# One core, graph network kernel: a new tail in which the Chebyshev terms of x1 come from row-tiled matmuls

### Which function is being tuned?

```python
# x (64,128,64), adj (64,128,128) sparse with a diagonal; gamma = 10, centers = 0.1 * arange(150)
e_k = exp(-10.0 * (adj[..., None] - centers) ** 2)
h   = softplus(e_k @ W1 + b1) - log(2)
w_l = softplus(h @ W2 + b2) - log(2)              # (64,128,128,64)
x1  = layernorm(x + sum(x[:, :, None, :] * w_l, axis=2))

d = sum(adj, -1) ** -0.5
L = eye - d[:, :, None] * adj * d[:, None, :]
T = [eye, L, 2 L L - eye, 2 L T2 - L]
out = layernorm(x1 + sum_k(T[k] @ x1 @ weight[k]) + bias)
```

### What does the change do?

The adjacency columns LT are divided by the degrees in place, by GpSimd, in two halves during the main loop; the degrees are made in two halves for that. The 9 logs go from the loop's end into the tail, one per group of graphs, out of PR into a buffer; fold becomes 8 matmuls against a stacked identity, which also adds the two halves. All four x1 @ weight terms of a group come from 8 matmuls of 64 rows and 256 columns (weigh), which use the upper and lower half of TensorE's rows in turn; ScalarE copies them out in two halves (copy_terms), and VectorE adds them to the adjacency products instead of the division by degrees. Of the last steps, by_degree and the final scaling go to GpSimd for most groups. The second last unit's layer 2 writes to another PSUM buffer. The verdict is read within the last group, the branch comes after the tail, and the general path, if taken, runs the tail again.

```diff
-DEG0 = 17
-DEG1 = UNITS - 5
+DEG_STEPS = [(17, 27), (29, UNITS - 5)]
+DEG_TAKEN = [27, UNITS - 4]
...
-        QF = Z0[:, :].rearrange("p (b a c) -> p b a c", b=GR, a=2)
-        QT = Z1[:, 0:512].rearrange("p (b i) -> p b i", b=GR // 2)
-        Q3 = Z1[:, 512:1024].rearrange("p (b c) -> p b c", b=GR)
-        Q2 = Z2[:, 0:512].rearrange("p (b c) -> p b c", b=GR)
-        Q1 = Z2[:, 512:1024].rearrange("p (b c) -> p b c", b=GR)
-        QO = PM[:, :].rearrange("p (b c) -> p b c", b=GR)
+        QF = PM[:, :].rearrange("p (b c) -> p b c", b=GR)
+        QT = PTPf[:, :].rearrange("p (b i) -> p b i", b=GR // 2)
+        QU = Z1[:, :].rearrange("p (k s m) -> p s k m", k=2, s=2)
+        P2, P1, P0 = (z.rearrange("p (b c) -> p b c", b=GR) for z in (Z0[:, 0:512], Z0[:, 512:1024], Z2[:, 0:512]))
...
-            def exp_z2(q, k, wait=True):
+            def exp_z2(q, k, wait=True, z=Z2):
                 act.wait_ge(S["s_z2"], q + 1)
                 if wait:
                     act.wait_ge(S["s_p"], q - 1)
-                nc.scalar.activation(y[:, k, :], Z2[:, :], ACT.Exp).then_inc(S["s_y"], 1)
+                nc.scalar.activation(y[:, k, :], z[:, :], ACT.Exp).then_inc(S["s_y"], 1)
...
-            def logs(n):
-                first, size = SETS[n]
-                act.wait_ge(S["s_dz"], DZ_SET[n])
-                nc.scalar.activation(PR[:, first:first + size, :], PR[:, first:first + size, :], ACT.Ln)\
-                    .then_inc(S["s_lnp"], 1)
             for k in range(2):
                 q = UNITS - 2 + k
                 exp_rbf(q, k)
                 exp_z1(q - 1, 1 - k)
                 exp_z2(q - 3, 1 - k)
                 ln_z1(q - 1, 1 - k)
-                logs(2 * k)
-                logs(2 * k + 1)
             exp_z1(UNITS - 1, 1)
             exp_z2(UNITS - 3, 1)
             ln_z1(UNITS - 1, 1)
-            logs(4)
-            exp_z2(UNITS - 2, 0)
...
+            exp_z2(UNITS - 2, 0, z=Z0)
             exp_z2(UNITS - 1, 1)
-            logs(6)
-            logs(7)
-            act.wait_ge(S["s_d"], 1)
-            nc.scalar.activation(lnd[:, :], deg[:, :], ACT.Ln).then_inc(S["s_di"], 1)
-            act.wait_ge(S["s_di"], 1)
-            nc.scalar.activation(dinv[:, :], lnd[:, :], ACT.Exp, scale=-0.5).then_inc(S["s_di"], 1)
-            logs(8)
-            act.wait_ge(S["s_fl"], 1)
-            general = act.value_load(flag[0:1, 0:1])
-            with act.If(general != 0):
...
+            verdict = []
+            def tail(T, function, first=False):
+                def logs(g):
+                    if g >= LOGBUFS:
+                        act.wait_ge(S["fold"], T["fold"] + g - LOGBUFS + 1)
+                    nc.scalar.activation(LB[:, g % LOGBUFS, :, :], PRODUCTS[:, :, GR * g:GR * g + GR], function)\
+                        .then_inc(S["log"], 1)
+                def copy_x1t(g):
+                    act.wait_ge(S["xt"], T["xt"] + g + 1)
+                    if g >= 2:
+                        act.wait_ge(S["u"], T["u"] + 2 * g - 2)
+                    nc.scalar.activation(x1t[:, g % 2, :, :], QT, ACT.Copy).then_inc(S["xte"], 1)
+                def copy_terms(k):
+                    g = k // 2
+                    act.wait_ge(S["u"], T["u"] + k + 1)
+                    if g >= len(US):
+                        act.wait_ge(S["xc2"], T["xc2"] + g - len(US) + 1)
+                    half = US[g % len(US)][:, HG * (k % 2):HG * (k % 2) + HG, :, :]
+                    nc.scalar.activation(half.rearrange("p (s k) w c -> p s k (w c)", k=2), QU, ACT.Copy)\
+                        .then_inc(S["uc"], 1)
...
+                for g in range(2):
+                    logs(g)
+                if first:
+                    degree_roots()
+                squares1(0)
+                root1(0)
+                logs(2)
+                squares1(1)
+                copy_x1t(0)
+                root1(1)
+                copy_terms(0)
+                copy_terms(1)
+                logs(3)
+                squares1(2)
+                copy_x1t(1)
+                root1(2)
+                logs(4)
+                for g in range(GROUPS):
+                    if first and g == GROUPS - 1:
+                        act.wait_ge(S["s_fl"], 1)
+                        verdict.append(act.value_load(flag[0:1, 0:1]))
+                    if g >= 2:
+                        root2(g - 2)
+                    if g + 1 < GROUPS:
+                        copy_terms(2 * g + 2)
+                    if g + 3 < GROUPS:
+                        squares1(g + 3)
+                    if g + 3 < GROUPS:
+                        root1(g + 3)
+                    if g + 1 < GROUPS:
+                        copy_terms(2 * g + 3)
+                    if g + 5 < GROUPS:
+                        logs(g + 5)
+                    if g >= 1:
+                        squares2(g - 1)
+                    if g + 2 < GROUPS:
+                        copy_x1t(g + 2)
+                root2(GROUPS - 2)
+                squares2(GROUPS - 1)
+                root2(GROUPS - 1)
+                squares2(GROUPS)
+                root2(GROUPS)
...
+            def degree_roots():
+                act.wait_ge(S["s_d"], 2)
+                nc.scalar.activation(lnd[:, :], deg[:, :], ACT.Ln).then_inc(S["s_di"], 1)
+                act.wait_ge(S["s_di"], 1)
+                nc.scalar.activation(dinv[:, :], lnd[:, :], ACT.Exp, scale=-0.5).then_inc(S["s_di"], 1)
+            act.wait_ge(S["s_p"], UNITS)
+            tail(FAST, ACT.Ln, first=True)
+            with act.If(verdict[0] != 0):
+                act.wait_ge(S["fin"], len(PIECES))
                 with act.Fori(0, OCTETS * GBLK * GSTEPS) as m:
...
-                pe.wait_ge(S["s_y"], q)
+                z = Z2
+                if q == UNITS - 2:
+                    z = Z0
+                    pe.wait_ge(S["s_e"], UNITS)
+                else:
+                    pe.wait_ge(S["s_y"], min(q, UNITS - 2))
                 for c in range(2):
-                    mm(Z2[:, 512 * c:512 * c + 512], b2rows[:, :], ones3[:, :], stop=False)
+                    mm(z[:, 512 * c:512 * c + 512], b2rows[:, :], ones3[:, :], stop=False)
                 pe.wait_ge(S["s_h"], q + 1)
-                quarters(Z2, w2bd[0:64, 0:64], w2bd[64:128, 64:128], h[:, q % 2, :], start=False)\
+                quarters(z, w2bd[0:64, 0:64], w2bd[64:128, 64:128], h[:, q % 2, :], start=False)\
                     .then_inc(S["s_z2"], 1)
             def transpose_block(bk):
@@ -782,26 +832,137 @@
                         args(q + 1)
                 if q == 1:
                     select_rows(0)
-                if DEG0 <= q < DEG1:
-                    lo, hi = ((q + n - DEG0) * B // (DEG1 - DEG0) for n in range(2))
-                    last = row_degrees(lo, hi)
-                    if hi == B:
-                        last.then_inc(S["s_deg"], 1)
+                for part, (begin, end) in enumerate(DEG_STEPS):
+                    if begin <= q < end:
+                        if part and q == begin:
+                            pe.wait_ge(S["s_d"], part)
+                        lo, hi = (HB * part + (q + n - begin) * HB // (end - begin) for n in range(2))
+                        last = row_degrees(lo, hi)
+                        if q == end - 1:
+                            last.then_inc(S["s_deg"], 1)
                 if q == UNITS - 1:
                     transpose_roots()
             layer2(UNITS - 2)
+            pe.wait_ge(S["s_t"], UNITS)
+            keep_awake(3, Z1)
             layer2(UNITS - 1)
-            pe.wait_ge(S["s_chk"], 1)
-            pe.wait_ge(S["s_e"], UNITS)
-            mm(Z0[0:1, 0:1], flagc[:, 7:8], onec[:, :]).then_inc(S["s_flp"], 1)
-            pe.wait_ge(S["s_lnp"], len(SETS))
-            pe.wait_ge(S["s_wl2"], 1)
-            pe.wait_ge(S["s_fl"], 1)
-            general = pe.value_load(flag[0:1, 0:1])
-            with pe.If(general != 0):
+            def flag_sum():
+                pe.wait_ge(S["s_chk"], 1)
...
+            verdict = []
+            def tail(T, first=False):
+                def fold(g):
+                    pe.wait_ge(S["log"], T["log"] + g + 1)
+                    if g >= 1:
+                        pe.wait_ge(S["sf"], T["sf"] + g)
+                    for b in range(GR):
+                        last = mm(QF[:, b, :], LB[:, g % LOGBUFS, :, b], twice)
+                    last.then_inc(S["fold"], 1)
...
+                def weigh(k):
+                    g, pairs = k // 2, HG // 2
+                    pe.wait_ge(S["xte"], T["xte"] + g + 1)
+                    if k >= 1:
+                        pe.wait_ge(S["uc"], T["uc"] + k)
+                    for s in range(pairs):
+                        for a in range(2):
+                            rows = slice(64 * a, 64 * a + 64)
+                            last = mm(QU[:, s, a, :], x1t[rows, g % 2, pairs * (k % 2) + s, :],
+                                      wu[rows, :, :].rearrange("p w c -> p (w c)"))
```

(327 more changed lines are left out.)

332 lines of the change are left out of this document (101 added, 231 removed).

### Where does the old version spend its time?

How to read it: one execution, slowest core, us unless ns; L and a number is a source line. 1 busy time by engine, 2 the same in 40 slices (tenths; PEclk the granted TensorE clock), 3 DMA queues, 4 the chain that set the end, 5 groups by cost and what they waited for, 6 DMA issues and landing times.

```text
span 329.4 us, 5855 instructions
## 1 busy us (share of the span) xinstructions
PE 288.3 (88%) x2070; PEld 154.7 (47%) x2070; DVE 206.0 (63%) x596; ACT 204.7 (62%) x265; POOL 138.9 (42%) x199
## 2 busy tenths in 40 slices
PE   7998695979879999999999967357899999999982
PEld 3752222212214333333343111044699999999971
DVE  4828878599962773554858995416547666574432
ACT  2268677689998999999999998603213313311112
POOL 6117767778787377701890000013334243331011
PEclk9589987879999999999999995559999999999998
DMA  6502859654946502951100000000000110111002
GB/s 204 196 2 58 153 107 81 104 107 110 97 99 97 129 16 68 149 89 33 55 0 2 0 1 2 1 5 2 0 2 0 35 32 2 34 32 34 17 18 64
DMA packets 24740, 18.41 MB, mean 56 GB/s; under 512 B 19814, under 2 KB 21302, under 8 KB 24710
## 3 DMA queue, kind: packets, MB, share of 16 engines
q1 hardware_dynamic: 21430, 11.48, 18.9%
q0 software_dynamic: 2928, 6.00, 11.0%
q10 hardware_dynamic: 352, 0.53, 0.5%
HBM read 13.90 MB, written 2.10 MB: 49 GB/s over the span
## 4 chain that ended last, share of the span: by engine, by line
PE 46%; DVE 17%; ACT 15%; issue 12%; POOL 6%; DMA 2%; ACTq 0%; POOLq 0%; DVEq 0%
PE Z L620 32%; PE PM L620 9%; DVE PR L1234 5%; ACT h L465 5%; ACT t L461 4%; ACT y L471 3%; DVE SRT L959 3%; PE Z L846 2%; POOL PT L1539 2%; DVE V L950 1%; POOL V L1481 1%; DMA V<-in_vx 1%; ACT PR L509 1%; DVE KEY L1002 1%; DVE SK L1007 1%
## 5 line engine op out<-in xcount | busy, mean ns | idle before, releaser
L1234 DVE SCALAR_TENSOR_TENSOR PR<-y,PR 128x128 f32<-128x128 f32 (+5 forms) x83 | 51.9, 634 | 33.7 <-ACT y L471 32.5
L1481 POOL DMA_INDIRECT V<-in_vx,idx x61 | 61.4, 1006 | 25.5 <-issue 17.1
L620 PE MATMUL Z<-e,cw 64*64 64x512 f32 x352 | 51.4, 655 | 3.3 <-ACT t L461 3.3
L471 ACT ACTIVATE y<-Z 128x1024 f32<-128x1024 f32 x44 | 45.7, 1038 | 10.6 <-PE Z L620 10.2
L620 PE MATMUL Z<-h,cw 64*64 64x512 f32 x352 | 51.5, 658 | 0.0
L455 ACT ACTIVATE e<-Z 128x1024 f32<-128x1024 f32 x44 | 45.4, 1031 | 9.4 <-PE Z L620 9.4
L461 ACT ACTIVATE t<-Z 128x1024 f32<-128x1024 f32 x44 | 45.7, 1040 | 4.5 <-PE Z L620 4.5
L465 ACT ACTIVATE h<-t 128x1024 f32<-128x1024 f32 x44 | 47.1, 1069 | 0.1
L620 PE MATMUL Z<-wu,h 128*128 128x128 f32 x196 | 38.0, 295 | 2.1 <-DVE y L1342 2.0
L620 PE MATMUL Z<-PT,cq 99*128 99x512 bf16 x88 | 28.0, 401 | 6.4 <-DVE PT L983 6.2
L1545 POOL TENSOR_TENSOR junk<-junk,X 128x512 f32<-128x512 f32 x8 | 10.2, 1281 | 54.4 <-DVE junk L1370 54.4
(11 more groups left out here) (193 smaller groups left out, 471.6 us busy)
## 6 DMA issues: line engine op xcount, KB each, us to landing
LT<-in_at SPq DMA_DIRECT2D x8, 512.0 KB, 5.2
PR<-in_at SPq DMA_DIRECT2D x8, 256.0 KB, 6.2
X<-V SPq DMA_DIRECT2D x122, 16.0 KB
out_y<-X SPq DMA_DIRECT2D x7, 256.0 KB, 2.6
V<-in_vx,idx POOLq DMA_INDIRECT x61, 5.4
cw<-in_c_w ACTq DMA_DIRECT2D x1, 417.5 KB, 4.0
cl<-in_c_l SPq DMA_DIRECT2D x1, 416.0 KB, 3.5
cq<-in_c_q SPq DMA_DIRECT2D x1, 288.0 KB, 5.3
```

The costliest lines, as they stand in the source:

```text
L471: nc.scalar.activation(y[:, k, :], Z2[:, :], ACT.Exp).then_inc(S["s_y"], 1)
L620: return nc.tensor.matmul(o, w, r, start=start, stop=stop)
L1234: ins = V_.scalar_tensor_tensor(dst, src, 1.0, dst, ALU.add, ALU.mult)
L1481: G.indirect_dma_start(V[:, a, :], None, vx_r, bass.IndirectOffsetOnAxis(ap=idx[:, a - FIX:a - FIX + 1], axis=0))\
```

### How fast was the old version?

| | before |
|---|---|
| median of 3 runs | 330.69 us (330.59 to 331.78) |
| profiled execution | 331.22 us, span 329.4 us |
| PE busy (TensorE matmul) | 288.3 us, 88% |
| PEld busy (weight loads) | 154.7 us, 47% |
| DVE busy (VectorE) | 206.0 us, 63% |
| ACT busy (ScalarE) | 204.7 us, 62% |
| POOL busy (GpSimd) | 138.9 us, 42% |
| chain that ended last | PE 46%; DVE 17%; ACT 15%; issue 12%; POOL 6%; DMA 2% |

### What was predicted before the run?

TensorE, within it the weight loads (busy 9.72 of 10 us), was taken to set the tail's pace. Gains of 9 (groups) + 10 (ahead of the tail) + 5 (ramp) = 24 us gave 306 us, range 298 to 317.

### Did it help?

Slower: a run takes 17.9% more time than it did.

The kernel after the change takes 390.57 us, against 330.95 us before in the same comparison: 1.179 times as long (95% interval 1.176 to 1.182). The profiled execution took 394.62 us. Some executions took 1 to 5% longer than the others of the same kernel, the profiled one here among them (mean granted clock 0.77, in the others 0.76 to 0.79); the ratios leave these out, and where a run has only two times the shorter one is to be compared.

What follows compares the result with a forecast made beforehand.

Steps and rivals of the forecast that it cites:

- the price of the fold: In each tail group, fold grows from 1.38 us to 16 instructions, about 1.8 us, at 0.114 us per float32 matmul.
- The terms: In each tail group, 16 matmuls of x1 terms, about 3.65 us, become 8 of half height and 256 columns, 1.8 us.
- the two halves overlap: In the tail's x1 terms, the half-height matmuls' two row halves overlap, the condition for the 1.8 us estimate.
- The forecast period of 10.1 us: In the tail, one group takes about 10.1 us in place of 11.4 us.
- The gain per group: In the tail, 1.3 us per group times some seven groups gives 9 us.
- Ahead of the tail: Before the tail, verdict wait, a log and a layer 2 wait go: 5 us for logs and layers, 5 us for verdict.
- freeing the last layer 2 from its wait: Ahead of the tail, the last layer 2 of 2.99 us waits for ScalarE to empty a buffer; this goes.
- the wait for the verdict on the inputs: Ahead of the tail, 4.02 us on the chain goes; 5 us estimated together with the last log's waits.
- idle time: In the loop, GpSimd's divisions fall into its idle time; no cost is given for them.
- The ramp: Up to the first result, shortens by some 5 us because the four terms no longer wait for each other.
- The rival: In the tail, half-height matmuls don't overlap and two copies each show about 1.1 us: 14.1 us per group, 338 us; slower 0.04.

### Why was the prediction wrong?

**The outcome.** It was forecast that the kernel would fall from 330.7 to 306 us; it rose to 390.6 us. The main cause is the fold, the matmuls that transpose the log sums of a group of 8 graphs in the tail: its weights, a graph's 128 sums, lie 32 bytes apart in the log buffer. A weight load of the fold took 0.25 us (16 in 3.95 us) where loads of contiguous weights take 0.114 us; behind these folds TensorE's granted clock fell from 2.4 to 1.2 GHz and stayed there from 264 us to the last matmul's end at 386 us, 122 us. With the buffer laid out contiguously, and nothing else changed, the kernel took about 325.6 us, at the full clock.

**The step that failed: the price of the fold.** The forecast let the fold grow to 16 instructions at the 0.114 us of other matmuls, 1.8 us. That price came from products whose weights lie side by side, and the change moves the graph index innermost in the buffer. 16 instructions took 3.95 us at 2.4 GHz and 3.99 us at 1.2 GHz, so what limits them is not the array's clock; with only the layout of their weights changed they took 1.93 us, so it is the read of the weights. The layout stands in the change, in `p (k m b) -> p k m b` and `LB[:, g % LOGBUFS, :, b]`. The Trainium skill, page "SBUF — State Buffer", section "Door 1: The DMA port swizzle", says that SBUF has lines of 16 bytes and that each access that crosses to a new line pays a penalty. With a step of 32 bytes every float lies in another line, and the trace agrees, 0.25 us against 0.114 us.

**The step left out: that the clock would stay.** The kernel before had a granted clock of 1.00 in the regular periods of its tail, one period per group, and the forecast took that for granted although it changed nearly every matmul there. A period took 10.7 us with the contiguous fold and 20.6 us in the changed kernel. Of these 9.8 us the fold is 2.1 us and the clock, in all the other matmuls, 7.8 us. Even the fold's share is small once the clock is down: at 1.2 GHz a fold took 4.07 us and a product with contiguous weights 3.67 us. Adding 8 matmuls on zeros per group to the changed kernel made it faster, 369.1 and 381.8 us in two executions. That is the clock's price seen from the other side.

**What keeps the clock down.** The half-height matmuls of the x1 terms (64 of TensorE's 128 rows) are the second part. With the terms from full-height matmuls, and the strided fold kept, the clock still fell behind a fold but was back at 1.00 within 8 us, and the kernel took 367.0 and 376.9 us in two executions. Half-height matmuls with a contiguous fold held 1.00 from 228 us to the last matmuls at 316 us. Neither of the two alone gives the 122 us at 1.2 GHz. Nor does it take a fold to keep the clock down: the changed kernel's last fold ends at 322.9 us, and the remaining 63 us, with the instructions that ran at 2.4 GHz when the buffer was contiguous, ran at 1.2 GHz to the end. What differs for them is the level that they met. Why the clock does not return there stays open.

**The terms.** For 8 half-height matmuls, 16 instructions, in place of 16 full ones, 1.8 us per group was forecast. They took 2.2 us (two lots of 1.1 us) at the full clock, about right. That the two halves overlap, on which this rested, held: as full-height matmuls of the same total of columns one lot took 1.94 us. The forecast period of 10.1 us (the forecast's own terms add up to 10.0 us) came out at 10.7 us once the fold was mended, against 11.4 us before. The gain per group was 0.7 us and not 1.3 us.

**Ahead of the tail.** It was forecast that moving the logs, freeing the last layer 2 from its wait and moving the wait for the verdict on the inputs would give 10 us. For the verdict the mechanism held: its 4.02 us left the chain, and the first fold starts 0.04 us after its log. But that fold began at 220.2 us in the changed kernel (before: 217.4 us) and at 216.3 us with the contiguous fold. The forecast put GpSimd's divisions into "idle time". While they ran, 9.67 us in one stretch, copies on VectorE took 2.03 us in place of 0.39 us, and TensorE waited 3.0 us for their result; another 2.7 us went into a new wait for the first half of the degrees. With the second half of the divisions moved into the tail, and the buffer contiguous, the first fold began at 210.4 us, 7.0 of the 10 us, and the kernel took about 320.3 us. Removing the wait for the degrees as well gave nothing more, about 322.9 us: it turned into a wait of 3.5 us for GpSimd's last block of distances.

The Trainium skill, page "SBUF — State Buffer", section "SBUF: two separate sides", says that GpSimd and some VectorE instructions, those in a two-port mode or with two inputs in SBUF, take a shared pair of ports as an exclusive lock, and that the other one blocks meanwhile. The trace agrees as far as it goes: copies of 0.39 us took 2.03 us beside the divisions and 0.39 us without them. That it was this lock, no run here shows.

**The ramp.** 5 us were forecast from the ramp, the stretch from the first fold to the first regular period. From the first fold to the last scaling took 109.3 us before, 105.6 us with the contiguous fold, so ramp and groups together gave 3.7 us and not 14 us. With the contiguous fold ScalarE writes the logs with a step, which takes 2.0 us in place of 1.05 us, and TensorE waited for them 2.6 us ahead of the first fold and 0.3 us ahead of the third. In between the granted clock was at 0.50 from 218 to 226 us, and the second fold took 3.3 us in place of 1.9 us.

**The rival.** The way to a slower kernel that the forecast named, matmuls that don't overlap and copies that set the pace, did not happen: in the regular periods with the contiguous fold, at 2.4 GHz, the halves overlap, and TensorE is busy for all of the 10.72 us and waits for no copy. The sign came out on the rival's side by another way.

### What carries over to other kernels?

Price a matmul by the layout of its stationary operand as well as by its shape: a load of 128 columns took 0.114 us contiguous and 0.25 us with a step of 32 bytes, and one string in a layout decided between 390.6 and 325.6 us. When a change replaces most matmuls of a stretch, treat the granted clock there as part of the forecast, and read it first in the result. Look at what VectorE does beside work that is put on an "idle" GpSimd: here the divisions cost 5 us at the end of the loop, in copies on VectorE, and next to nothing in the tail, where the first regular period began 34 us behind the first fold with and without them.

### What did the runs show of the hardware that was not expected?

The granted clock can be 0.50 while TensorE shows no gap: in every window of 10 us from 270 to 380 us it is busy for 10.00 us, with 8.2 us of weight loads or more. The Trainium skill, page "TensorE: Matmul & The Clock Gate", section "Part 1: The HAM clock gate", lists the lower clock as that of the idle array, and says that activity releases it; here it was granted to an array that the profile shows as busy throughout, and the measurement decides. A matmul's busy time in the profile is thus no sign that the clock will be kept.

A strided float32 access costs on ScalarE's writes too: a log of 128x1024 took 1.05 us written contiguously and 1.98 us written with a step of 512 bytes.
